# Attention's output with dimensions on partitions, and key blocks taken by twos

**Profile.** One profiled execution on the slowest core, in us unless ns is written; L12 is line 12 of the kernel. 1 busy time (PEld: TensorE's weight loads), 2 busy tenths in 40 slices (PEclk: granted clock), 3 DMA queues, 4 the chain that ended last, 5 costly groups with the idle time before them and its releaser, 6 DMA issues. The chain is left out here.

```text
span 1287.0 us, 21899 instructions
## 1 busy us (share of the span) xinstructions
PE 1109.4 (86%) x7594; PEld 791.0 (61%) x7594; DVE 808.5 (63%) x1364; ACT 582.1 (45%) x895; POOL 463.3 (36%) x579
## 2 busy tenths in 40 slices
PE   3799964999999999999998789689878589999797
PEld 2688852454454555545543577578777478888685
DVE  1566643788887777778874376365521167767576
ACT  1222201566666666666777233243333255555311
POOL 3343431122222222222221331111345478787663
PEclk9899975899999999989999799689999699999898
DMA  9122242011111111111000000400000489999545
GB/s 271 33 83 81 82 123 73 15 42 44 50 44 45 40 41 44 43 46 40 28 3 2 26 1 1 142 1 1 1 1 2 161 279 320 318 304 330 175 130 196
DMA packets 90009, 117.76 MB, mean 92 GB/s; under 512 B 25755, under 2 KB 51483, under 8 KB 89926
## 3 DMA queue, kind: packets, MB, share of 16 engines
q1 hardware_dynamic: 78646, 89.58, 21.7%
q0 software_dynamic: 8544, 24.67, 6.6%
q10 hardware_dynamic: 2736, 2.43, 0.7%
HBM read 80.44 MB, written 35.18 MB: 90 GB/s over the span
## 5 line engine op out<-in xcount | busy, mean ns | idle before, releaser
L724 DVE TENSOR_REDUCE negmax<-m_ps 128x1 f32<-128x512 f32 (+3 forms) x608 | 368.5, 655 | 123.3 <-PE m_ps L810 83.7
L706 ACT ACTIVATE probs<-s_ps 128x1024 f32<-128x1024 f32 (+3 forms) x384 | 289.6, 809 | 145.0 <-PE s_ps L824 141.5
L800 PE MATMUL m_ps<-k_stack,q_stack 64*128 64x512 f32 (+3 forms) x768 | 219.3, 433 | 27.6 <-DVE negmax L724 16.2
L800 PEld LDWEIGHTS m_ps<-k_stack,q_stack 64*128 64x128 f32 x768 | 105.3, 193 | 167.7 <-DVE negmax L724 133.5
L656 POOL TENSOR_SCALAR_AFFINE_SELECT probs<-probs 128x512 f32<-128x512 f32 x128 | 81.2, 634 | 351.8 <-ACT probs L706 351.8
L838 PE MATMUL o_ps<-probs,v_cur 128*32 128x512 f32 (+3 forms) x1536 | 169.5, 514 | 0.7 <-ACT o_sb L670 0.3
L824 PE MATMUL s_ps<-q_stack,k_stack 64*128 64x512 f32 (+3 forms) x768 | 131.2, 378 | 24.4 <-DMA q_stack<-shiftT_l 19.7
L1468 PE MATMUL bo_ps<-vb,gate 128*128 128x128 f32 x576 | 92.4, 302 | 19.9 <-POOL gate L1245 12.0
L824 PEld LDWEIGHTS s_ps<-q_stack,k_stack 64*128 64x128 f32 x768 | 77.7, 192 | 42.3 <-DMA q_stack<-shiftT_l 20.9
L1468 PEld LDWEIGHTS bo_ps<-vb,gate 128*128 128x128 f32 x576 | 83.7, 213 | 30.8 <-issue 14.0
L1266 ACT ACTIVATE gate<-bs_ps 128x512 f32<-128x512 f32 (+1 forms) x96 | 46.7, 490 | 114.1 <-PE bs_ps L1454 113.8
(11 more groups left out here) (267 smaller groups left out, 2435.1 us busy)
## 6 DMA issues: line engine op xcount, KB each, us to landing
AN<-in_ew_dram SPq DMA_DIRECT2D x93, 256.0 KB, 4.8
slot_y<-y_out SPq DMA_DIRECT2D x31, 512.0 KB, 5.5
q_stack<-qk_turned SPq DMA_DIRECT2D x192, 64.0 KB, 2.3
k_stack<-qk_turned SPq DMA_DIRECT2D x96, 64.0 KB, 2.3
qk_turned<-qkT_h SPq DMA_DIRECT2D x16, 320.0 KB, 2.6
qk_turned<-qkT_l SPq DMA_DIRECT2D x16, 320.0 KB, 3.1
Y<-in_X_dram SPq DMA_DIRECT2D x4, 1024.0 KB, 11.9
x_rows<-AN SPq DMA_DIRECT2D x1, 4096.0 KB, 13.2
```

Source lines behind the costliest of these rows:

```text
L706: nc.scalar.activation(probs[u % 3][:, 2 * hp:2 * hp + 2, off:], s_ps[hp][:, :, off:], ACT.Exp).then_inc(s["exped"], 1)
L724: nc.vector.tensor_reduce(out, wide, AX.X, ALU.max, negate=True).then_inc(s["drained"], 1)
L800: last[j] = nc.tensor.matmul(m_ps[(slot + j) % BANKS][:, i * w:(i + 1) * w], qs[par][TILE * j:TILE * (j + 1), tb // HALF_TB, hp, tb % HALF ...
```

**Timings so far.**

| what | us |
|---|---|
| median of three runs | 1289.56 (1287.33 to 1292.62) |
| the profiled execution | 1288.77, its span 1287.0 |
| TensorE matmuls busy | 1109.4 (86%) |
| VectorE busy | 808.5 (63%) |
| ScalarE busy | 582.1 (45%) |
| GpSimd busy | 463.3 (36%) |

**Reference program.**

```python
xn = _layernorm(x)
Q = apply_rope((xn @ Wq).reshape(Bs, Ts, H, dh))          # H = 32, dh = 16
K = apply_rope((xn @ Wk).reshape(Bs, Ts, Hkv, dh))        # Hkv = 8
V = (xn @ Wv).reshape(Bs, Ts, Hkv, dh)
scores = einsum('bkgtd,bksd->bkgts', Qh, Kh) / sqrt(dh)   # causal
out = einsum('bkgts,bksd->bkgtd', softmax(scores), Vh)
x = x + out.reshape(Bs, Ts, C) @ Wo + ffn0(xn)
xn = _layernorm(x)
x = x + attn1(xn) + experts(xn)                           # logits = xn @ router_w + router_b
```

**Patch.**

- The output stays as TensorE makes it. Each half of a group is copied once to SBUF; eight transfers of 16 partitions x 512 put its numerators and its sums into two tiles (`o_num`, `o_den`) that hold two groups on 128 partitions. Every second group VectorE inverts a half of 128 x 512 sums and GpSimd multiplies. The transposes, the second copy and the small reciprocals are gone.
- SyncE sends these 16 transfers a group; the order of its loads is another, at the start and within a group.
- TensorE goes by two units: scores and maxima of both, then the values of the two units before. There are four buffers of probabilities for three.
- The mixing stage reads `AN` already transposed; it is unrolled, and its bindings are made in tiles 4 to 7. The last half is inverted and scaled there. The router's weights are loaded during attention.
- The values are kept without their ones, which are set once in the three buffers of a group's values. The binding, expert and shared stages use the new tiles for buffers of their own.

```diff
+def invert_sums(nc, dve, r, two, tc):
+
+    dve.wait_ge(r.o_moved[tc], 2 * G * 16 * 2 * (two + 1))
+    return nc.vector.reciprocal(r.o_den[:, tc], r.o_den[:, tc])
+
+
+def scale_output(nc, r, two, tc):
+
+    b, k = two // KT, two % KT
+    return nc.gpsimd.tensor_tensor(
+        r.AN[:, b * TB + tc * (CH // P):b * TB + (tc + 1) * (CH // P), k * P:(k + 1) * P],
+        r.o_num[:, tc].rearrange("p (n t) -> p n t", t=P), r.o_den[:, tc].rearrange("p (n t) -> p n t", t=P), ALU.mult)
...
     LAG = 2
+    NPROBS = 4
...
-    TURN_O0 = COPY_O0 + 1
     COPY_O1 = LAG
-    TURN_O1 = COPY_O1 + 1
+    DIVIDE_0 = COPY_O0 + 4
+    DIVIDE_1 = COPY_O1 + 4
     TURN_LATE = 1
-    TURN_EARLY = TURN_O0 + 1
+    TURN_EARLY = COPY_O0 + 2
...
+            def move_o(g, tc):
+                sp.wait_ge(s["o_read"], 2 * g + tc + 1)
+                if g >= 2:
+                    sp.wait_ge(s["divided"], 2 * (g // 2 - 1) + tc + 1)
+                rows = slice(G * DH * (g % 2), G * DH * (g % 2 + 1))
+                for part, dst in enumerate((r.o_num, r.o_den)):
+                    for h in range(G):
+                        row = 2 * DH * h + DH * part
+                        sp.dma_start(dst[rows.start + DH * h:rows.start + DH * (h + 1), tc],
+                                     r.o_sb[row:row + DH, tc]).then_inc(r.o_moved[tc], 16)
+
+            sp.wait_ge(s["padded"], 5)
+            load_k(1)
+            load_q(1, 0)
             send_shift(0, 0)
-
+            load_q(1, 1)
+            sp.wait_ge(s["padded"], 9)
+            load_k(2)
+            load_q(2, 0)
             for g in range(NG):
                 send_shift(g, 1)
+                if g == 0:
+                    load_q(2, 1)
+                else:
+                    if g + NBUF - 1 < NG:
+                        sp.wait_ge(s["scored"], 2 * NU * g)
+                        load_k(g + NBUF - 1)
+                        load_q(g + NBUF - 1, 1)
+                    move_o(g - 1, 1)
                 if g + NBUF < NG:
                     sp.wait_ge(s["scored"], 2 * NU * g + 2 * (LAST0 + 1))
                     load_q(g + NBUF, 0)
+                move_o(g, 0)
                 if g + 1 < NG:
                     send_shift(g + 1, 0)
-                if g + NBUF < NG:
-                    sp.wait_ge(s["scored"], 2 * NU * (g + 1))
-                    load_k(g + NBUF)
-                    load_q(g + NBUF, 1)
+            move_o(NG - 1, 1)
...
             for g in range(NG):
-                for u in range(NU):
+                for u in range(0, NU, 2):
                     for what in near[g, u][0:1]:
                         fill(what)
                     scores(g, u, 0)
                     scores(g, u, 1)
-                    for what in near[g, u][1:]:
+                    for what in near[g, u][1:] + near[g, u + 1][0:1]:
                         fill(what)
-                    if u >= LAG:
-                        pv(g, u - LAG)
-                    elif g > 0:
-                        pv(g - 1, NU + u - LAG)
-                    for what in turns[g, u]:
+                    scores(g, u + 1, 0)
+                    for what in near[g, u + 1][1:]:
+                        fill(what)
+                    scores(g, u + 1, 1)
+                    for before in (u - LAG, u + 1 - LAG):
+                        if before >= 0:
+                            pv(g, before)
+                        elif g > 0:
+                            pv(g - 1, NU + before)
+                    for what in turns[g, u] + turns[g, u + 1]:
                         fill(what)
             for u in range(NU - LAG, NU):
                 pv(NG - 1, u)
-            turn_o(NG - 1, 1)
```

More of the change, by code:

```diff
@@ L548, in phase_attention, with divides @@
     slots, at = {}, 0
-    for what in prologue + [w for g in range(NG) for u in range(NU) for w in near[g, u] + turns[g, u]] + [("turn_o", NG - 1, 1)]:
+    for what in prologue + [w for g in range(NG) for u in range(0, NU, 2)
+                            for w in near[g, u] + near[g, u + 1] + turns[g, u] + turns[g, u + 1]]:
         slots[what] = at
         at += 2 if what[0] == "pair" else 1
-    by_act = sorted(slots[what] for what in slots if what[0] == "turn_o")
-    def reduced(slot):
-        return slot + 1 - sum(1 for other in by_act if other <= slot)
+    def divides(g, u):
+        if u == DIVIDE_0 and g % 2 == 1:
+            return [(g // 2, 0)]
+        if u == DIVIDE_1 and g % 2 == 0 and g > 0:
+            return [(g // 2 - 1, 1)]
+        return []
     with ExitStack() as ctx:
@@ L563, in phase_attention @@
         v = [sb_(f"v_cur{i}", [P, TB, 2 * DH]) for i in range(NBUF)]
-        probs = [sb_(f"probs{i}", [P, G, CH]) for i in range(3)]
+        probs = [sb_(f"probs{i}", [P, G, CH]) for i in range(NPROBS)]
         zero = sb_("zero_rows", [2, 2, CH])
@@ L567, in phase_attention @@
         late_shift = sb_("late_shift", [P, G * HALF_TB])
[L568 to L572, removed]
+        shiftT = [sb_(f"shiftT{i}", [G * HALF_TB, 2, P], F32R) for i in range(2)]
         s_ps = [ctx.enter_context(nc.psum_tensor(f"s_ps{i}", [P, 2, CH], F32)) for i in range(2)]
@@ L596, in send_shift @@
             def send_shift(g, half):
-                sp.wait_ge(s["drained"], reduced(slots["turn_shift", g, half]))
+                sp.wait_ge(s["drained"], slots["turn_shift", g, half] + 1)
                 for j in range(2):
-                    for part, src in enumerate((shiftT_h[half], shiftT_l[half])):
+                    for part in range(2):
                         row = TILE * j + SHIFT_ROW + part
                         sp.dma_start(f32(qs[g % NBUF][row:row + 1, half]).rearrange("a h (n t) -> a (h n) t", t=P),
[L602 to L608, removed]
+                                     f32(shiftT[half][2 * HALF_TB * j:2 * HALF_TB * (j + 1), part])).then_inc(
+                                         shift_in[half][g % NBUF], 16)
+            def move_o(g, tc):
[11 more added lines that the diff above has]
+            load_q(1, 0)
             send_shift(0, 0)
+            load_q(1, 1)
+            sp.wait_ge(s["padded"], 9)
+            load_k(2)
+            load_q(2, 0)
             for g in range(NG):
                 send_shift(g, 1)
+                if g == 0:
[6 more added lines that the diff above has]
+                    move_o(g - 1, 1)
                 if g + NBUF < NG:
@@ L627, in _, with scale @@
                 pad_stacks(nc, qs[i], ks[i], s["padded"])
+            pool.wait_ge(s["padded"], 4 * (NBUF - 1) + 1)
+            for i in range(NBUF):
+                nc.gpsimd.memset(v[i][:], 1.0).then_inc(s["padded"], 1)
             def take_v(g):
-                nc.gpsimd.tensor_copy(v[g % NBUF][:], r.V[:, g // HKV * TB:(g // HKV + 1) * TB, g % HKV]).then_inc(s["v_ready"], 1)
-            def normalise(g, tc):
-                pool.wait_ge(s["rden_done"], 2 * g + tc + 1)
+                nc.gpsimd.tensor_copy(v[g % NBUF][:, :, 0:DH], r.V[:, g // HKV * TB:(g // HKV + 1) * TB, g % HKV]).then_inc(s["v_ready"], 1)
+            def scale(two, tc):
+                pool.wait_ge(s["inverted"], 2 * two + tc + 1)
                 pool.sem_inc(s["mask_go"], 1)
[L635 to L642, removed]
+                scale_output(nc, r, two, tc).then_inc(s["divided"], 1)
+            pool.wait_ge(s["padded"], 4 * (NBUF - 1) + 1 + NBUF)
             take_v(0)
@@ L653, in _ @@
                     pool.sem_inc(s["mask_go"], 1)
-                    blk = probs[u % 3][:, :, off:off + P]
+                    blk = probs[u % NPROBS][:, :, off:off + P]
                     nc.gpsimd.affine_select(out=blk, in_=blk, compare_op=ALU.is_ge, fill=0.0, base=0,
                                             pattern=[[0, G], [1, P]], channel_multiplier=-1).then_inc(s["masked"], 1)
[L658 to L662, removed]
+                    if u == LAST0 and g % 2 == 0 and g > 0:
+                        scale(g // 2 - 1, 1)
+                    if u == NU - 1 and g % 2 == 1:
+                        scale(g // 2, 0)
         @block.scalar
@@ L734, in take_shift @@
                 dve.wait_ge(s["shift_hi"], 2 * g + half + 1)
-                if g > 0:
-                    dve.wait_ge(shift_in[half][(g - 1) % NBUF], 64 * ((g - 1) // NBUF + 1))
-                nc.vector.tensor_tensor(shiftT_l[half][:], m_ps[slot % BANKS][0:G * HALF_TB, 0:P], f32(shiftT_h[half][:]),
+                nc.vector.tensor_tensor(shiftT[half][:, 1], m_ps[slot % BANKS][0:G * HALF_TB, 0:P], f32(shiftT[half][:, 0]),
                                         ALU.subtract).then_inc(s["drained"], 1)
[L740 to L745, removed]
             def take(what):
@@ L758, in _ @@
             for g in range(NG):
-                for u in range(NU):
-                    for what in near[g, u]:
+                for u in range(0, NU, 2):
+                    for what in near[g, u] + near[g, u + 1]:
                         take(what)
[L762 to L765, removed]
```

(152 more changed lines are left out.)

132 lines of the change are left out of this document (44 added, 88 removed).

**After the run.** Run time went up by 7.8%.

The changed kernel took 1389.65 us (median of four runs, 1385.18 to 1393.93) where the kernel before took 1288.44: 1.078 times as long, 95% interval 1.0735 to 1.0825. It is 101 us slower, and my prediction of 1274 us (1244 to 1302) missed it.

What follows compares the result with a forecast made beforehand. TensorE was taken to bound attention (busy 95.76 of 100 us). 1289.6 - 12 - 13 + 18 = 1283 us if SyncE's queue sets the pace, about 1249 if not; leaning to the queue, but allowing for slack: 1274 us, range 1244 to 1302.

Steps and rivals of the forecast that it cites:

- The sum: Whole kernel: 1289.6 - 12 - 13 + 18 = 1283 us if SyncE's queue sets the pace, about 1249 if not.
- The queue: SyncE's in-order queue in attention: 16 more transfers a group, ahead of the next shift rows; 15 groups lose 15 to 20 us.
- that chain: SyncE's queue, from a group's first scores to its last shift rows landed: 23.9 us and 16 issues.
- My two sums: Whole kernel: 1283 us if the queue sets the pace, about 1249 us if it doesn't.
- the queue's whole brake: Attention: the transposes' 21 us don't come back, and 15 groups lose about 15 to 20 us.
- moves of 0.62: Strongest slower case, SyncE's queue: 0.62 us a move, 33.8 us a group, 15 groups lose 48 us, about 1313 us.
- The reciprocal's length: New 128x512 reciprocals: estimated 2.8 us each, 16 of them, at about 5.3 ns a column.
- partly hidden: The 16 new reciprocals of 2.8 us each overlap in part with other work; the 1249 us sum adds 5 us.
- The start: Before the first unit: TensorE's 17.05 us wait for shift rows gets shorter, giving back about 12 us.
- The mixing stage: 16 sets of transposes gone (about 10 us), bindings later, staging copies gone: 13 us saved in all.
- the transposes: Attention: 32 sets of four output transposes, 0.66 us each, taken away: about 21 us of TensorE.
- My time for the change without the queue's brake: Whole kernel if the queue doesn't set the pace: 1289.6 - 21 - 12 - 13 + 5, about 1249 us.

**Why the prediction was wrong.**

**The main cause.** TensorE and VectorE work in order, and three PSUM banks of maxima tie them together; three parts of the change (the pairing of units, the long reciprocals, the moves in SyncE's queue) each make one of them stand still, the other soon waits, and the clock falls with it. The number of banks was not varied. In the changed kernel TensorE did 626 matmuls in 100 us of attention and not 808, at a granted clock of 0.81 and not 0.98. That is how the 101 us were lost. Taken out one by one from the changed kernel (1389.7 us), the parts gave back:

| taken out | time, us | given back, us |
|---|---|---|
| the pairing of units | 1357.4 | 32 |
| the long reciprocals (16 of 512 columns done) | 1361.1 | 29 |
| 12 of the 16 moves a group | 1353.9 | 36 |
| pairing and reciprocals | 1314.4 | 75 |
| all three | 1242.9 | 147 |

The intervals of the single figures are 6 to 9 us either way, so the first three can't be ranked. By the ratios to the kernel before, run beside each, the last figure is 140, and the others lie within 3 us of these. All three together give back more than their sum (97), so they hide behind one another. Without them the rest of the change is 3% faster than the kernel before (1242.9 us; three quarters of the moves, and so of the output, and nearly all of the inversion are missing from it). The pairing alone is enough for the whole outcome: put into the kernel before, with the fourth buffer of probabilities that it needs, it took that from 1286.9 to 1387.8 us, 101 us. Of the moves, 12 of the 16 a group cost 72 us with neither of the other two; no run has the long reciprocals as the only one of the three.

**I gave the pairing no price.** The sum counted what each engine loses or gains and treated "by twos" as a change of form. This is the step that failed. Measured alone in the kernel before, it cost 101 us. With row maxima over a quarter of their columns the pairing cost 22 us instead (27 by the ratios), so about three quarters of it go through VectorE: TensorE first makes maxima for two units and waits for VectorE, which is full (2.91 of 3 us), then runs 16 value matmuls (1.7 us at 2.4 GHz, 3.2 at 1.2), in which VectorE runs dry, for 3.48 us in one place of the changed kernel. VectorE also waited 45.1 us, and not 1.7, for the turned maxima, which now come behind the values of two units. I read it so, and no run isolates it: the value matmuls of one unit, which had stood between the scores of two, were the work that TensorE could do while VectorE and ScalarE caught up.

**The clock was taken as given.** I used 2.4 GHz durations throughout. With the pairing alone in the kernel before, attention went from 493.7 to 595.3 us. TensorE was busy for 467.4 and 531.7 us of it and idle for 26.5 and 63.7: 64 us are the same matmuls at a lower clock (0.96 to 0.87), 37 us are idle time. In the changed kernel a clock of 0.50 followed the 1.88 us wait behind a reciprocal. The Trainium skill, "TensorE: Matmul & The Clock Gate", section "A second HAM failure mode: psum-queue depth-cycling", describes a kernel whose short TensorE idles between groups, as it cycles through PSUM banks, made the clock swing between its two levels. The swing is seen here too: 1.00, 0.53 and 0.50 in three successive windows of 3 us of that kernel. But with row maxima over a quarter of their columns the same kernel was idle for as large a share of attention (11.1% against 10.7%) and kept 0.98 where it had 0.87. So the share of idle time doesn't tell when the clock falls; what in the order of waits and matmuls does was not settled.

**The queue was the right worry, at too low a price.** I had worked out that SyncE's queue makes a group 31.9 us at 0.5 us a move and 33.8 at 0.62. (The fixed terms of that chain add up to 23.7 us and not 23.9, which changes nothing.) A move took 0.61 us, and where pairing and long reciprocals were gone, a group took 34.3 us. So there the mechanism was right and its term was mis-sized, by my taking 0.5 as the likely case. My two sums put the queue's whole brake at 34 us (1283 against 1249), and at 64 us with moves of 0.62 (1313 against 1249); sending 4 of the 16 moves took 72 us off. I also missed the larger of the waits through which it acts. TensorE's wait for the shift rows came to 11.4 us. VectorE waited 83.1 us for the moved sums, 55 of them inside the loop, and held the maxima back behind them: in one place TensorE stood still for 4.68 us behind a wait of 5.52. In the changed kernel itself VectorE waited 39.7 us, only 9.5 of them inside the loop, and the moves' weight was 36 us; through which waits they cost that much was not taken apart.

**The reciprocal's length was near, its effect was not.** I estimated 2.8 us from 16 columns and one; it took 3.35. But I let 16 of them cost 5 us in all, "partly hidden". They cost 29 us in the changed kernel and 43 us with units one at a time (1357.4 to 1314.4), not far below the 53.6 us that they are long: VectorE was busy for 79.5 of 100 us in the kernel before, and in the changed one TensorE was seen to wait 1.88 us behind a reciprocal.

**What held.** The start: I said 12 us, it was 14.5 (the first wait fell from 17.05 to 3.03 us). The mixing stage: I said 13 us, it was 8.9. For the transposes I said 21 us. With the three costs gone attention's scores took 479 us against 494; four moves a group and a short reciprocal are still in that number. My time for the change without the queue's brake, 1249 us, was close to the 1242.9 of that kernel, in part by luck: its terms were off both ways, and it holds 5 us for long reciprocals that this kernel doesn't have. The gain was there, and it was lost in waits.

**What to carry to other kernels.**

In a loop where one engine in order feeds another through a few buffers, ask of every change how long each of the two now runs without the other, and compare it with what the buffers hold; the sums of busy time don't see it. Bunching the work of TensorE that nobody waits for cost 101 us here, so keep it spread between the products that others must consume. Before a long instruction or a wait for a late transfer is put on an engine that is 80% busy, charge its full length as the upper bound (29 to 43 of 53.6 us were paid here), and count the issues of an in-order queue by the duration of the nearest kind.

**What was not expected of the hardware.**

- Issuing a transfer from SBUF to SBUF, 16 partitions x 512, took SyncE 0.61 us, near the 0.60 to 0.66 us of the small ones from SBUF to SBUF. From DRAM to SBUF it took 0.46 us in the median during attention, from SBUF to DRAM mostly 0.37 to 0.39 before it (up to 0.53). Elsewhere in the kernel some issues took over 1 us. So around attention it went with source and destination, and not with the size (4 to 320 KB); that shapes differ too was not taken apart.
- A reciprocal costs (3350 - 164) / 511 = 6.2 ns a column, a row maximum of 512 columns 0.68 us in all, or 1.3 ns a column. The Trainium skill, "VectorE: DVE Perf Modes", section "First, the fixed hardware budget", says that the reciprocal is an iterative divide with a repeat count of 8. The trace agrees in kind: a column of it costs nearly five times that of a maximum. The repeat count itself shows in no run.
- The kernel before with units by twos had a TensorE clock of 0.85 in a stretch in which TensorE was idle for 9.9 of 100 us; with maxima over a quarter of their columns it kept 1.00 while idle for 11.6.
